# Two PSUM copies of a causal attention loop moved later in the order of their engines

**Profiler page.** How to read it: one execution, slowest core, us unless ns; L and a number is a source line. 1 busy time by engine, 2 the same in 40 slices (tenths; PEclk the granted TensorE clock), 3 DMA queues, 4 the chain that set the end, 5 groups by cost and what they waited for, 6 DMA issues and landing times. The chain is left out here.

```text
span 1645.0 us, 25517 instructions
## 1 busy us (share of the span) xinstructions
PE 1474.1 (90%) x9683; PEld 913.2 (56%) x9683; DVE 993.0 (60%) x1912; ACT 677.0 (41%) x1656; POOL 395.1 (24%) x403
## 2 busy tenths in 40 slices
PE   7998999999999988887798939849989999997876
PEld 5665566544666665565695727634446666643334
DVE  4676383433466655456476367688887875664455
ACT  3775262244366635343301243414556666610002
POOL 3000031000101110006403034357784553200000
PEclk7999899999699999999798979979999999998899
DMA  2000001410000000000031202011010101379990
GB/s 90 2 2 4 0 1 57 151 38 26 15 1 2 2 15 1 9 13 1 1 125 47 70 10 76 2 38 38 29 49 14 27 14 21 65 178 230 233 209 13
DMA packets 18933, 78.98 MB, mean 48 GB/s; under 512 B 3912, under 2 KB 5750, under 8 KB 14336
## 3 DMA queue, kind: packets, MB, share of 16 engines
q1 hardware_dynamic: 18816, 77.40, 17.8%
HBM read 72.11 MB, written 1.08 MB: 44 GB/s over the span
## 5 line engine op out<-in xcount | busy, mean ns | idle before, releaser
L193 PE MATMUL psum<-ident 128*128 128x128 f32 x1360 | 178.0, 287 | 55.5 <-DVE wide L2108 20.9
L193 PEld LDWEIGHTS psum<-ident 128*128 128x128 f32 x1360 | 166.6, 200 | 74.9 <-DVE wide L2108 21.5
L184 POOL TENSOR_TENSOR rstd<-var,minus_half 128x4 f32<-128x4 f32 x30 | 30.6, 1022 | 620.7 <-DVE var L143 583.3
L472 ACT ACTIVATE pt<-psum,quad_max 128x128 f32<-128x128 f32 (+3 forms) x256 | 133.5, 525 | 77.6 <-DVE quad_max L510 73.9
L510 DVE TENSOR_REDUCE quad_max<-psum 128x1 f32<-128x128 f32 (+3 forms) x256 | 113.5, 485 | 77.0 <-PE psum L403 76.9
L2594 PE MATMUL psum<-pt,slots 128*128 128x512 f32 x256 | 125.4, 643 | 28.1 <-DVE pt L2732 28.1
L2573 PE MATMUL psum<-slots,xn_t 128*128 128x512 f32 x256 | 113.2, 602 | 19.6 <-DVE pt L2719 19.6
L2323 ACT ACTIVATE p<-psum,duo_max 128x512 f32<-128x512 f32 x128 | 86.8, 684 | 64.1 <-DVE duo_max L2358 61.7
L2594 PEld LDWEIGHTS psum<-pt,slots 128*128 128x128 f32 x256 | 50.9, 206 | 101.7 <-issue 50.9
L2358 DVE TENSOR_REDUCE duo_max<-psum 128x1 f32<-128x512 f32 x128 | 82.3, 685 | 36.7 <-PE psum L2245 36.6
L2573 PEld LDWEIGHTS psum<-slots,xn_t 128*128 128x128 f32 x256 | 49.4, 193 | 82.6 <-issue 57.3
(11 more groups left out here) (466 smaller groups left out, 2948.7 us busy)
## 6 DMA issues: line engine op xcount, KB each, us to landing
pt<-scratch_out_gates SPq DMA_DIRECT2D x32, 512.0 KB, 15.4
heads<-scratch_out_gates SPq DMA_DIRECT2D x32, 512.0 KB, 10.5
slots<-in_s_l0f SPq DMA_DIRECT2D x8, 514.0 KB, 3.6
wide<-scratch_gates SPq DMA_DIRECT2D x8, 512.0 KB, 7.0
slots<-in_s_l3v SPq DMA_DIRECT2D x8, 512.0 KB, 3.6
slots<-in_s_l3o SPq DMA_DIRECT2D x8, 512.0 KB, 4.9
weights<-in_w_l1a SPq DMA_DIRECT2D x1, 2624.0 KB, 9.4
slots<-in_s_l2f SPq DMA_DIRECT2D x4, 578.0 KB, 4.4
```

The lines of the kernel that those rows point to most:

```text
L193: nc.tensor.matmul(m.ps[bank][:, 0:P], m.ident[:, :], m.ident[:, :], start=True, stop=True, skip_group_check=True)
L472: nc.scalar.activation(m.quad_p[:, i % 2, g, 0:keys], m.ps[g][:, 0:keys], ACT.Exp, bias=m.quad_max[:, i % 2, g:g + 1], accum_out=sum_colum ...
```

**Timings so far.**

- time, median of 3: 1646.82 us (1641.6 to 1648.84)
- profiled execution: 1646.82 us, span 1645.0 us
- PE, DVE, ACT, POOL busy in the span: 90%, 60%, 41%, 24%
- mean granted clock: 0.94
- first, last start of the loop's exponentials (L472), both layers: 22.8 us, 578.4 us
- period of a group in layer 1 (times copy L522, 501.85 to 519.32): 17.47 us
- granted clock, 499.00 to 516.50 us: 1.00

**Computes.**

```python
H, HD, LD = 16, 64, 32
q_blhd = einsum('bld,dhk->blhk', x_bld, Wq)
latent_bll = einsum('bld,dc->blc', x_bld, Wkv_down)
k_blhd = einsum('blc,chk->blhk', latent_bll, Wk_up)
v_blhd = einsum('blc,chk->blhk', latent_bll, Wv_up)
attn = einsum('bqhd,bkhd->bhqk', q_blhd, k_blhd) / sqrt(HD)
attn = softmax(where(mask, attn, neg_inf), axis=-1)      # causal mask
y_blhd = einsum('bhqk,bkhd->bqhd', attn, v_blhd)
out = einsum('bqhd,hdo->bqo', y_blhd, Wout)
...
x = x + L0_attn(layernorm(x)); x = x + L0_xattn(...); x = x + L0_ffn(...)
x = x + L1_attn(layernorm(x)); ...
```

**Patch.** In the VectorE stream the copy of a finished group's spread shares from its turn bank to `quad_times` now follows the maxima of heads 2 and 3 of set i (and the group's reciprocals, which fall into another step), where it stood ahead of them. In the ScalarE stream the copy of the next group's queries (`take_ahead`) now follows all four exponentials and the turn copies of the step, where it stood after the second exponential. No instruction is added or removed, and the order on TensorE and GpSimd is as before.

```diff
--- before.py
+++ after.py
@@ -474,14 +474,14 @@
                                      accum_out=sum_column(g, b, j, qt)).then_inc(m.quad_exp, 1)
                 if g == 1 and a.ends_group(i - 3):
                     take_output((i - 3) // a.group_sets)
-                if g == 1 and a.projects(i - 1):
-                    take_ahead((i + 2) // NQ)
                 if g >= 2 and taken:
                     quad_take(copy, act, m, a, n, taken.pop(0))
         elif a.ends_group(i - 3):
             take_output((i - 3) // a.group_sets)
         for kt in taken:
             quad_take(copy, act, m, a, n, kt)
+        if a.projects(i - 1):
+            take_ahead((i + 2) // NQ)
 
 
 def quad_gpsimd(nc, pool, m, a, groups, shares, output):
@@ -515,16 +515,16 @@
         n = i - 1
         if before and i in before:
             before[i](dve)
+        if i < SETS:
+            maxima(i, (2, 3))
+        if a.ends_group(n):
+            dve.wait_ge(m.quad_exp, GROUP * (a.sets0 + n) + GROUP)
+            invert(n // a.group_sets).then_inc(m.quad_inverted, 1)
         if a.ends_group(i - 3):
             group = (i - 3) // a.group_sets
             wait(dve, m.quad_scaled, m.inverted0[a.name] + group - 1)
             bank = turn_filled(dve, m, a.share[group])
             nc.vector.tensor_copy(m.quad_times[:, group % 2, :], bank).then_inc(m.quad_taken[a.share[group][0]], 1)
-        if i < SETS:
-            maxima(i, (2, 3))
-        if a.ends_group(n):
-            dve.wait_ge(m.quad_exp, GROUP * (a.sets0 + n) + GROUP)
-            invert(n // a.group_sets).then_inc(m.quad_inverted, 1)
         if 0 <= n < SETS:
             for kt in range(0, n % NQ + 1, 2):
                 quad_take(nc.vector.tensor_copy, dve, m, a, n, kt)
```

**Predicted.** TensorE was taken as the engine the others follow at layer 1 group ends; six delays of 1.4 us (8.4 us) and two of 0.15 us gave 8.7 us, so 1655.5 us, range 1650 to 1660 us.

**Outcome.** Run time went up by 0.70%.

| | before | after |
|---|---|---|
| median of 19 runs, us | 1649.0 (1641.6 to 1654.77) | 1659.88 (1650.27 to 1667.86) |
| profiled execution, us (span) | 1646.82 (1645.0) | 1656.52 (1654.7) |
| instructions | 25517 | 25517 |
| mean granted clock in the span | 0.94 | 0.942 |
| PE waits for the share copy, layer 1 | none | six, each 1.45 us of the weight load, 1.21 us of the matmuls |

The kernel after takes 1.0070 of the time before, 95% interval 1.0052 to 1.0089. Of 1649.0 us that is 11.5 us more (8.6 to 14.7). The two medians alone lie 10.9 us apart.

The account below looks back on a forecast made before the run.

Parts of the forecast that it names:

- waits were added up at a constant clock: Layer 1 group ends: TensorE's delay of some 1.4 us counted six times, 8.4 us, with no clock term.
- two small terms: Seventh layer 1 group end and layer 0's inner one: 0.69 us copy against 0.54 us idle, 0.15 us each.
- Place and number of the waits: Six group ends with share and ahead together: second four transposes wait for the share bank, some 1.4 us each.
- ScalarE move: Query copy of 0.60 us goes into the 0.63 us wait before the next set's first exponential; almost free.

**Why the prediction missed at the edge, and what it had right.**

**Main cause.** On VectorE, the copy of a finished group's spread softmax sums out of their PSUM bank (the share copy, out of the share bank) was placed behind two maxima, and that bank is one that TensorE wants for its next transposes. At six group ends of layer 1 TensorE's weight load stands idle for 1.45 us and its matmuls for 1.21 us until the copy is done, and the whole loop is paced by it: the period of a group went from 17.47 to 18.90 us, 6 x 1.43 = 8.6 us. With the VectorE move alone the kernel took 1.0066 of the time before; with the same late copy, but with the next group's query projection made ahead of the shares, so that the two uses change banks, 0.9985. The bank is the cause, not the place of the copy as such.

**The step that failed: waits were added up at a constant clock.** The prediction added six waits and two small terms, 8.7 us in all, and had no term for the granted clock of TensorE; it took for granted that an idle 1.4 us on TensorE costs 1.4 us. The measured loss is 11.5 us (8.6 to 14.7). In the profiled execution the granted clock was 1.00 for 2 us behind one of the six waits and 0.57 in the 4 us that followed; the same scores took 1.79 us instead of 1.13 us, and that group took 1.30 us more. With the VectorE move alone two groups did so, 20.21 us each instead of 18.91 us. In the profiled executions, twelve such idle waits (six with both moves, six with the VectorE move alone) were followed by three low stretches; the same place of the loop had none in the eighteen group ends of the three kernels without the wait, and none where matmuls filled it, twelve more.

What is left beyond six waits, 2.9 us (0 to 6.1 us by the interval), would be about two such stretches in an average execution; this is an estimate from 1.30 us a stretch and was not counted. The interval reaches down to the waits alone, so for this change the size of the clock's part stays open. The mean granted clock does not settle it either: two stretches would lower it by about 0.002 over the whole execution, and single executions of one kernel differ by more (0.936 to 0.947 after the change).

That idle waits bring the low clock is shown at a larger wait: with the share copy put behind the next copy of VectorE too, 0.6 us later still, the kernel took 1.019 of the time, its granted clock in the stage 0.84, and with matmuls put in to keep TensorE busy in the same waits 1.0077, at a clock of 1.00. The intervals, 1.0142 to 1.0238 and 1.0048 to 1.0106, do not touch. For the change itself, filling the wait with matmuls gave 1.0035 (1.0013 to 1.0057) against 1.0070 (1.0052 to 1.0089): the direction agrees and the long group is gone from the trace, but the intervals overlap. The Trainium skill, "TensorE: Matmul & The Clock Gate", section "HAM oscillation — how this bites in real kernels", tells of waits between pieces of matmul work that send the array back to half rate, so that the next piece starts cold. The trace with the longer waits agrees: the scores right behind one of them took 2.07 us where they take 1.13 us. The waits in that section's example are DMA waits of about 3 to 5 us; that one was 1.81 us of the matmuls, and the one in the change's own trace 1.21 us.

**Place and number of the waits: right.** The prediction had worked out from the order of bank use that the second four of eight transposes meet the share bank, only where shares and next queries follow each other, six times. The trace shows six waits of TensorE on that copy and none before. It put each at 1.4 us; 1.43 us was measured. Two slips of about 0.1 us nearly cancel in that figure: VectorE came from the start of the maxima to the end of the copy in 1.62 us (1.71 us was added up), and the scores started 0.59 us after the released four transposes, where half of a run of eight took 0.49 us. The Trainium skill, "PSUM — Partial Sum Buffer", section "Summary: rules for kernel authors", has engines read one bank while matmuls go to another, guarded by bank. This kernel guards its banks so, and the trace shows what a guard costs when the reader comes late: the weight load of the transposes started 0.05 us after the copy ended.

**ScalarE move: right.** The prediction had the later copy of the next group's queries fall into an idle wait of 0.63 us on ScalarE, at no cost. With that move alone the kernel took 0.9978 of the time (0.9953 to 1.0003), at an unchanged period of 17.47 us.

**Small terms: too large.** The prediction gave 0.15 us each to two other group ends, where the share bank is wanted only a set later, since 0.69 us of copy was set against 0.54 us idle. No such delay showed: at the one in layer 0 the later maxima started 2.31 us after the transposes before and 2.30 us after the change, and at the seventh group of layer 1 it was 2.30 us too. Successive operations of VectorE start 0.60 to 0.62 us apart where each is recorded with 0.68 us, so the copy just fits.

**Range.** The time stands where 1.0070 of 1649.0 us puts it, 1660.5 us, half a microsecond over the top of the range of 1650 to 1660 us. The range was centred on a median of three runs, 1646.82 us, which 19 runs put 2.2 us higher, and on a sum without the clock, 2.8 us short. Its upper side had no room for both; either alone would have left the time inside.

**What to carry to other kernels.**

A PSUM copy that seems to have slack on its own engine is bound by the next use of its bank: before moving it, follow the bank's rotation to the next writer, here the second of two transposed blocks in the very next step, and either keep the copy early or exchange banks so that the next use lies a step later. An idle wait on TensorE is to be priced at its length plus, some of the time, a stretch at half clock behind it: small for waits of 1.45 us of the weight load here (1.3 us more behind one or two of six), dear for 2.05 us (4.2 to 5.7 us more behind four of six). If a wait can't be removed, filling it with matmuls whose result nobody reads takes that second part away: at the longer waits 31 us lost became 12.7 us.

**What the runs showed of the hardware.**

- A wait that is only 0.6 us longer can lose far more than 0.6 us. At waits of 1.45 us of the weight load, one or two groups of six lost 1.3 us to the clock in the two profiled executions; at 2.05 us, in one, four of six lost 4.2 to 5.7 us, with the granted clock at 0.50 from about 491 to 504.5 us in the longest of them.
- Where that wait of 2.05 us was filled with matmuls, the granted clock in the stage was 1.00 instead of 0.84.
- VectorE operations from PSUM follow each other more closely than their recorded lengths: copy to copy 0.60 us, copy to maxima 0.62 us, at a recorded 0.68 us.
